# The first pair of the lead: bound rows set by VectorE, and sums and exponential ahead of the queries' and keys' projection

**Profiler page.** One profiled execution on the slowest core, in us unless ns is written; L12 is line 12 of the kernel. 1 busy time (PEld: TensorE's weight loads), 2 busy tenths in 40 slices (PEclk: granted clock), 3 DMA queues, 4 the chain that ended last, 5 costly groups with the idle time before them and its releaser, 6 DMA issues. The chain is left out here.

```text
span 2777.0 us, 102912 instructions
## 1 busy us (share of the span) xinstructions
PE 2428.1 (87%) x45278; PEld 1876.2 (68%) x45278; DVE 1627.0 (59%) x3400; ACT 1709.3 (62%) x2183; POOL 933.4 (34%) x1511
## 2 busy tenths in 40 slices
PE   7388645688999999999999999999999999972887
PEld 4255422466787888887787878778788888842554
DVE  7833179788776777566766656677642111167431
ACT  7222134557778787778778777877777767662221
POOL 1178710233222224422222442222243222110787
PEclk9598866799999999999999999999999999986988
DMA  6656511212212122212212221221222111162565
GB/s 225 180 98 107 71 42 31 64 55 59 60 56 63 54 58 62 73 55 67 55 56 65 68 66 55 66 57 56 62 77 59 48 43 51 51 213 69 108 105 72
DMA packets 185103, 207.18 MB, mean 75 GB/s; under 512 B 35984, under 2 KB 151712, under 8 KB 184480
## 3 DMA queue, kind: packets, MB, share of 16 engines
q1 hardware_dynamic: 158880, 165.60, 19.9%
q0 software_dynamic: 24576, 34.10, 7.7%
q10 hardware_dynamic: 1152, 0.26, 0.0%
HBM read 131.68 MB, written 76.02 MB: 75 GB/s over the span
## 5 line engine op out<-in xcount | busy, mean ns | idle before, releaser
L1816 PEld LDWEIGHTS at_mix<-at_val,at_ew 128*64 128x64 f32 x34816 | 1214.0, 137 | 191.3 <-issue 19.8
L1338 ACT ACTIVATE at_ew<-at_ring 128x1024 f32<-128x1024 f32 (+1 forms) x1280 | 1125.4, 898 | 329.7 <-PE at_ring L1798 322.4
L1816 PE MATMUL at_mix<-at_val,at_ew 128*64 128x68 f32 x34816 | 1251.0, 223 | 1.6 <-issue 0.7
L1798 PE MATMUL at_ring<-at_qT,at_kT 98*64 98x512 bf16 (+3 forms) x5120 | 694.0, 351 | 37.4 <-ACT at_ew L1338 25.9
L1259 POOL TENSOR_SCALAR_AFFINE_SELECT at_ew<-at_ew 128x256 f32<-128x256 f32 x512 | 248.8, 488 | 1026.2 <-ACT at_ew L1338 1024.7
L1623 DVE TENSOR_TENSOR at_mixed<-at_mix,at_prob 128x272 f32<-128x272 f32 x256 | 112.3, 439 | 483.2 <-PE at_mix L1816 480.5
L1798 PEld LDWEIGHTS at_ring<-at_qT,at_kT 98*64 98x64 bf16 x5120 | 224.2, 111 | 95.7 <-ACT at_ew L1338 40.8
L1281 POOL TENSOR_TENSOR at_val<-at_vo,at_val 128x256 f32<-128x256 f32 x384 | 273.8, 733 | 7.5
L356 POOL DMA_INDIRECT out_dram<-ffn_xn,ffn_idx_all x128 | 202.9, 1586 | 52.1 <-issue 34.4
L1881 PE MATMUL at_side<-at_w_all,at_turned 128*64 128x512 f32 (+1 forms) x1024 | 202.8, 542 | 17.5 <-ACT at_turned L1354 13.2
L346 POOL DMA_INDIRECT ffn_xn<-table,ffn_idx_all x128 | 125.0, 976 | 276.4 <-DMA ffn_idx_all<-ffn_idx_hi 238.1
(11 more groups left out here) (249 smaller groups left out, 2705.1 us busy)
## 6 DMA issues: line engine op xcount, KB each, us to landing
table<-ffn_xn SPq DMA_DIRECT2D x32, 512.0 KB, 6.4
q_parts<-at_parts SPq DMA_DIRECT2D x64, 192.0 KB, 2.6
k_parts<-at_parts SPq DMA_DIRECT2D x64, 192.0 KB, 3.0
at_qT<-q_parts SPq DMA_DIRECT2D x128, 96.0 KB
at_kT<-k_parts SPq DMA_DIRECT2D x64, 192.0 KB
ffn_front<-in_L_attn_x_dram SPq DMA_DIRECT2D x16, 512.0 KB, 4.8
ffn_w_in<-in_L_ffn_w_dram SPq DMA_DIRECT2D x32, 256.0 KB, 3.8
at_xin<-out_dram SPq DMA_DIRECT2D x32, 256.0 KB, 6.8
```

The lines of the kernel that those rows point to most:

```text
L1338: act.activation(ew[u % NE_BUF][:, a:b], ring[u % 2][:, a:b], ACT.Exp).then_inc(s["exp_ready"], 1)
L1798: lastm = pe.matmul(ring[u % 2][h:h + HALF, at:at + (CH - t) * P], kT[q][:, kc + j * P + h:kc + j * P + h + HALF], qT[q][:, qc + t * P:qc ...
L1816: m = pe.matmul(mix[block_of[u] % 2][h:h + HALF, t * K * VW:(t + 1) * K * VW], ew[u % NE_BUF][:, col + h:col + h + HALF], val[q][:, tile0 ...
```

**Timings so far.**

| what | us |
|---|---|
| median of 3 runs | 2778.96 |
| lowest and highest | 2778.82, 2782.81 |
| the profiled execution: its time | 2778.75 |
| the profiled execution: its span | 2777.0 |
| TensorE matmuls, busy | 2428.1 (87%) |
| VectorE, busy | 1627.0 (59%) |
| ScalarE, busy | 1709.3 (62%) |
| GpSimd, busy | 933.4 (34%) |
| first instruction of the attention, start | 345.77 |
| one normalising instruction (L1487), median and longest of 64 | 0.411, 1.970 |
| granted clock of TensorE, 660 to 680 and 680 to 700 | 0.83, 1.00 of full |

**Computes.**

```python
q = (x @ Wq).reshape(B, S, H, D).transpose(0, 2, 1, 3)      # k and v alike; H = 16, D = 16
logits = (x @ Wr).reshape(B, S, H, K).transpose(0, 2, 1, 3) # K = 4
node_probs = jax.nn.softmax(logits, axis=-1)
expected_pos = jnp.cumsum(node_probs, axis=2) - node_probs
# cos and sin tables, interpolated at expected_pos
cos_w = jnp.einsum('bhsk,bhskd->bhsd', node_probs, cos)
sin_w = jnp.einsum('bhsk,bhskd->bhsd', node_probs, sin)
q_r = q * cos_w + rotate_half(q) * sin_w                    # k_r alike
node_w = jnp.einsum('bhik,bhjk->bhij', node_probs, node_probs)
scores = jnp.einsum('bhid,bhjd->bhij', q_r, k_r) * SCALE + jnp.log(node_w + 1e-08)
attn = jax.nn.softmax(jnp.where(causal[None, None], scores, -jnp.inf), axis=-1)
out = jnp.einsum('bhij,bhjd->bhid', attn, v).transpose(0, 2, 1, 3).reshape(B, S, E) @ Wo
```

**Modification.** GpSimd's four memsets of the bound rows are taken out; VectorE does them after it has normalised the first pair, and a new semaphore, `rows_set`, tells TensorE. For the first pair alone, ScalarE takes the exponential and the next pair's inverse root ahead of the copy of queries and keys, and TensorE does the running sums ahead of the projection of queries and keys, which waits until VectorE has taken the positions.

```diff
@@ GpSimd
                 ch(pool.memset(eps_t[:, :], EPS))
-                for q in range(2):
-                    ch(pool.memset(qT[q][KQ:KS, :], 0.0))
-                    ch(pool.memset(kT[q][KQ:KS, :], 1.0))
                 ch(pool.memset(late_qk[:, :], 0.0))
@@ ScalarE
                 def lead(new, fin):
...
+                    if new == 0:
+                        for step in (copy_turned, copy_v_logits, softmax_exp, next_rsqrt, copy_qk, trig):
+                            step()
+                        return
                     for step in (copy_turned, copy_v_logits, copy_qk, softmax_exp, next_rsqrt, square, high_part, middle_part,
                                  low_part, trig):
@@ VectorE
                 statistics(0)
                 normalise(0)
+                for q in range(2):
+                    dve.memset(qT[q][KQ:KS, :], 0.0).then_inc(s["rows_set"], 1)
+                    dve.memset(kT[q][KQ:KS, :], 1.0).then_inc(s["rows_set"], 1)
@@ TensorE
                 def lead(new, fin):
...
+                    if new == 0:
+                        turn_inputs()
+                        project_values()
+                        steps(new, fin)[4]()
+                        pe.wait_ge(s["pos_taken"], 1)
+                        project_qk()
+                        return
                     for step in (turn_inputs, project_values, project_qk, sums_before, turn_rotated, take_high_off,
                                  take_middle_off, turn_squares):
@@ TensorE, first_visit
                     pe.wait_ge(s["consts_ready"], 3)
+                    pe.wait_ge(s["rows_set"], 4)
                     begin_visit(0)
```

More of the change, by code:

```diff
@@ L1077, in build_attention @@
                  "top_ready topT_ps shift_ready shift_loaded max_step "
-                 "oT_ps oT_copied post_ps post_summed abs_ready").split()
+                 "oT_ps oT_copied post_ps post_summed abs_ready rows_set").split()
         s = {n: sem(n) for n in names}
```

**Effect.** New time over old: 0.9975, so close to no change.

The changed kernel took 2777.17 us, the median of 10 runs (2770.04 to 2780.37). The kernel before took 2782.44 us in 10 runs alongside (2778.82 to 2786.47). The ratio is 0.9975 with a 95% interval of 0.9966 to 0.9984; of 2782.44 us that is 7.0 us, 4.5 to 9.5. The forecast was 2772 us, 6.8 us under the 2778.96 that was known then; the ratio applied to 2778.96 gives 2772.0.

The account below looks back on a forecast made before the run. The prediction took the lead's first pair, a serial stretch, to set all that follows through VectorE; 4.6 + 4.6 - 0.7 - 1.7 = 6.8 us under 2778.96 gave 2772 us, range 2768.5 to 2776.5.

Parts of the forecast that it names:

- The memsets hold VectorE up, 4.6 us: First pair of the lead: without GpSimd's memsets alongside VectorE's normalising, the turned input's copy could start 4.6 us earlier.
- The exponential goes ahead of the projection of queries and keys, 4.6 us more: First pair: the exponential, at 368.08, could start when that projection starts, about 363.5, again 4.6 us earlier.
- an overrun of up to 1 us: First pair: memsets on VectorE fall in its wait of about 6 us for logits, overrunning by about 1 us or less.
- Given back, 0.7 us for the copy and the table load and 1.7 us for TensorE's lower clock: First pair: table load behind the copy of queries and keys loses 0.7 us; projection partly at lower clock loses 1.7.
- The first product near 371, 6.8 us earlier: First pair: its products, at 377.68 before, should start near 371, from a summed saving of 6.8 us.
- The end moves with it: Whole kernel: every later pair follows the first through VectorE, so the end should move with the first pair's products.
- The way to slower: Main stage: four more 20 us stretches at clock 0.83 instead of 1.00, 3.4 us each, giving 2785.8 us; slower: chance 0.05.

**Why the prediction held, and where its steps were off.**

The main cause of the gain: in the kernel before, GpSimd's four memsets of two rows ran while VectorE normalised the first pair, and VectorE was held up by them. With only these memsets moved to VectorE the first product of the first pair came 4.55 us earlier and the kernel's time fell to 0.9977 of before (0.9968 to 0.9986); with them left on GpSimd but started after the normalising it came 4.29 us earlier. With the order of the exponential, the sums and the projection alone changed, and the memsets as before, it came 1.29 us earlier. The whole change brought 5.94 us there and 7.0 us (4.5 to 9.5) in the total.

*The memsets hold VectorE up, 4.6 us.* Forecast from two normalising instructions that took 3.64 us and ended 0.16 us after the last memset. Right in cause and size: the copy of the turned input came 4.59 us earlier, and the next bound was, as forecast, ScalarE's scaling of the weights.

*The exponential goes ahead of the projection of queries and keys, 4.6 us more.* Measured: the exponential came 8.91 us earlier in all, so 4.32 beyond the first term. VectorE's four memsets ran until 360.24, 0.3 us after the logits had been copied at 359.92; the forecast had allowed for an overrun of up to 1 us and expected less.

*Given back, 0.7 us for the copy and the table load and 1.7 us for TensorE's lower clock.* Right in mechanism, too small: this is the term that was mis-sized. The angles were ready 8.68 us earlier, the sine started only 5.71 us earlier, so 3.0 us were given back against 2.4. The clock's part was 2.46 us, since the projection took 6.11 us in place of 3.65: TensorE had stood idle for 2.8 us, and the granted clock was at 0.50 (1.2 GHz) when the projection began and rose only near its end; the forecast had taken about two thirds of this loss. The copy and the table load cost the other 0.5 us, a little under the forecast's 0.7. With TensorE kept busy through that gap by matmuls that nothing reads, the projection took 3.65 us at a clock of 1.00 and the sine followed the angles by 0.53 us, not 3.0. With ScalarE's sine put ahead of its copy of queries and keys, it followed by 0.03 us.

*The first product near 371, 6.8 us earlier.* It came 5.94 us earlier, which is 371.7 on the clock of the profile before: the sum missed by the two terms above (0.6 too little given back, 0.3 too much from the exponential).

*The end moves with it.* All later pairs did: the second pair's sums of products 5.94 us earlier, the attention units 6.9 us. The extra 0.9 us is the third pair's projection, which in the profile of before ran in large part at the lower clock and took 5.56 us against 3.65. No step of the forecast has this. In the old order the step was slow in two profiles of three and in the new one in none of four, so whether the change has a part in it stays open. The total of 7.0 us lies close to the forecast's 6.8, partly through such differences and not because each term was met; that it lies so close is luck, as its interval reaches from 4.5 to 9.5. The level, 2777.17, is 5 us above the forecast 2772 and just above its range's 2776.5, because the kernel before, too, measured 2782.44 alongside it where three runs had given 2778.96. The forecast was a difference from 2778.96, and by the measured ratio that is 2772.0. The ratio's interval is 0.16% to 0.34% faster, so it leaves open whether the kernel is faster by over 0.2%.

*The way to slower,* more stretches of the main stage at a low clock, did not come about: the mean granted clock of the profiled execution was 0.935 against 0.933 before.

**What to carry to other kernels.**

In a serial start-up stretch, look at what the helper engines do at the same time: here four small memsets on GpSimd cost VectorE's chain over 4 us, and to start them a little later was enough to get 4.29 of them back at the first product. When an order is changed to bring one step forward, look for what now stands behind the step that went back, here the sine with its table load behind a copy that waits for TensorE. And a gap opened on TensorE can cost again behind it, through the lower clock: after 2.8 us without work the projection took 6.11 us in place of 3.65.

**What the runs showed of the hardware.**

In these rows the hold-up depends on the kind of VectorE instruction. Timeline of the kernel before, 349 to 353:

```profile
349.24 1.80 POOL L1248 MEMSET at_qT<- 2x2048 bf16 x1
...
349.62 1.45 DVE L1474 TENSOR_SCALAR at_var<-at_mv 128x2 f32<-128x2 f32 x1
351.10 1.80 POOL L1249 MEMSET at_kT<- 2x2048 bf16 x1
...
351.77 0.16 DVE L1481 TENSOR_TENSOR at_rs<-at_rs,at_var 128x2 f32<-128x2 f32 x1
351.96 0.96 DVE L1482 TENSOR_SCALAR at_rs<-at_rs 128x2 f32<-128x2 f32 x1
...
352.95 1.80 POOL L1248 MEMSET at_qT<- 2x2048 bf16 x1
352.96 0.16 DVE L1483 TENSOR_TENSOR at_rs<-at_rs 128x2 f32<-128x2 f32 x1
```

Two TENSOR_SCALAR instructions on two elements a partition took 1.45 and 0.96 us, where the same kinds take 0.17 in the changed kernel's later pairs; both end within 0.03 us of a memset's end (351.04 and 352.90). The TENSOR_TENSOR instructions between them took 0.16 us with a memset running. The Trainium skill, SBUF — State Buffer, section "Who interferes with whom", has VectorE and GpSimd share one pair of ports that one instruction holds to its end, which tensor_scalar can need in its fast modes and tensor_tensor with two inputs in SBUF only against GpSimd instructions that read SBUF. These rows agree, for a memset reads nothing; the mode in which the TENSOR_SCALAR instructions ran is in no row.

VectorE's memset of zeros over 2 x 2048 bf16 appears as 1024 uint32 and took 0.91 us; that of ones stayed bf16 and took 1.76 us, close to GpSimd's 1.80. The Trainium skill, VectorE: DVE Perf Modes, section "Zero memsets can be issued as uint32 (trn2)", states that a zero memset of 2-byte elements can be issued at 4 bytes per element, half the elements. The 0.91 against 1.76 us agrees.
